# A four-layer graph network on eight cores: the second key block's edges of the third attention stay in PSUM

## What was changed

For the third layer alone (`EDGES_IN_BANK`), the edges of the second key block (m = 1) are written back into the bank they were read from, over the spread, and VectorE reads them there and writes the weights to the weight buffer; the first block stays as it was. The parts of a pair now always run first block first, for graph 3 too. VectorE waits ahead of each weight of the second block until all four edges of the pair are done, and the bank is free again when the four weights are done, not when the four edges are. The numbers of edges, weights and products stay. All four engines' lists are in a new order; the diff shows the parts of the lists around the third layer and the first line of GpSimd's.

```diff
--- before.py
+++ after.py
@@ -31,6 +31,7 @@
 FLOOR = 2.0 ** -80
 GV = P + 1
 NBLOCKS = 2
+EDGES_IN_BANK = (3,)
 DIRECT = (3,)
 GROUPS = ((0, 3), (3, 6), (6, 8))
 UNITS = [(g, nb) for g in range(3) for nb in range(NBLOCKS)]
@@ -54,50 +55,50 @@
     tensor="""
...
-        1:project2 3:aggregate2 0:values3 0:rows3 3:hidden2/1 3:hidden2/0 0:offsets3 1:turn_x3 2:turn_silu/0 0:turn_K3
-        1:rows3 2:turn_silu/1 2:project2 0:spread3/1 1:offsets3 3:turn_silu/0 0:spread3/0 3:turn_silu/1 3:project2
-        2:turn_x3 1:spread3/1 1:turn_K3 1:values3 2:rows3 0:attend3 2:offsets3 3:turn_x3 2:values3 1:spread3/0
-        0:turn_out3 3:rows3 2:turn_K3 2:spread3/1 3:offsets3 1:attend3 3:turn_K3 2:spread3/0 3:values3 1:turn_out3
-        3:spread3/1 3:spread3/0 2:attend3 2:turn_out3 3:attend3""",
...
+        2:hidden2/1 1:project2 3:aggregate2 0:rows3 0:values3 3:hidden2/1 3:hidden2/0 0:offsets3 1:turn_x3
+        2:turn_silu/0 0:turn_K3 1:rows3 2:turn_silu/1 2:project2 1:offsets3 0:spread3/1 3:turn_silu/0 3:turn_silu/1
+        1:values3 0:spread3/0 1:turn_K3 3:project2 2:turn_x3 1:spread3/1 2:rows3 0:attend3 3:turn_x3 2:offsets3
+        1:spread3/0 3:rows3 0:turn_out3 2:turn_K3 3:offsets3 2:spread3/1 2:spread3/0 1:attend3 3:turn_K3 2:values3
+        3:spread3/0 1:turn_out3 2:attend3 3:spread3/1 3:values3 2:turn_out3 3:attend3""",
     scalar="""
...
-        2:tanh2/1 3:squares/1 3:squares/0 1:x3_T 2:silu_T/0 0:factors3 0:exponentials3 2:silu_T/1 3:tanh2/0 3:tanh2/1
-        0:edges3/1 3:silu_T/0 3:silu_T/1 1:exponentials3 0:edges3/0 1:factors3 1:values3 2:x3_T 1:edges3/1 3:norm/D
-        0:out3_T 3:x3_T 2:exponentials3 2:values3 1:edges3/0 2:factors3 2:edges3/1 3:exponentials3 1:out3_T 2:edges3/0
...
+        3:squares/1 0:values3 3:squares/0 1:x3_T 0:exponentials3 2:silu_T/0 2:silu_T/1 3:tanh2/0 3:tanh2/1 0:factors3
+        0:edges3/1 3:silu_T/0 1:factors3 3:silu_T/1 1:exponentials3 0:edges3/0 2:x3_T 1:values3 1:edges3/1 3:norm/D
+        3:x3_T 0:out3_T 2:exponentials3 1:edges3/0 2:factors3 2:edges3/1 3:exponentials3 2:edges3/0 1:out3_T 2:values3
     vector="""
...
-        2:silu/0 1:norm/D 0:logits3 2:silu/1 1:kmax3 3:gate/0 3:gate/1 3:silu/0 2:residual2 1:logits3 3:silu/1
-        2:moments/D 0:weights3/1 2:norm/D 1:split3 3:residual2 3:moments/D 0:weights3/0 2:kmax3 1:weights3/1 2:logits3
-        0:normalise3 3:kmax3 1:weights3/0 3:logits3 2:weights3/1 0:moments/F 2:weights3/0 0:norm/F 1:normalise3
-        3:weights3/0 1:moments/F 3:weights3/1 2:normalise3 1:norm/F 2:residual3 3:normalise3 2:moments/F 3:residual3
-        3:moments/F 2:norm/F 3:norm/F""",
...
+        1:moments/D 2:gate/1 0:kmax3 2:silu/0 1:norm/D 0:logits3 2:silu/1 1:kmax3 3:gate/0 3:gate/1 3:silu/0
+        2:residual2 3:silu/1 1:logits3 2:moments/D 0:weights3/1 2:norm/D 1:split3 3:residual2 3:moments/D 0:weights3/0
+        2:kmax3 1:weights3/1 2:logits3 3:kmax3 0:normalise3 1:weights3/0 3:logits3 2:weights3/1 0:moments/F
+        2:weights3/0 0:norm/F 1:normalise3 3:weights3/0 1:moments/F 2:normalise3 3:weights3/1 2:residual3 1:norm/F
+        2:moments/F 3:normalise3 3:residual3 3:moments/F 2:norm/F 3:norm/F""",
     gpsimd="""
-        0:split0 0:own_terms 0:limits 0:x_terms 2:limits 1:x_terms 0:residual0 3:limits 0:rsqrt/T 0:bias_parts
...
+        0:split0 0:limits 0:x_terms 1:x_terms 0:residual0 2:limits 0:rsqrt/T 0:own_terms 2:x_terms 0:bias_parts
...
@@ -205,6 +206,8 @@
             return [(self.head_added, heads_added(g, UNITS[args[0]][0]))]
         if name in ("spread0", "spread3"):
             s = int(name[-1])
+            if s in EDGES_IN_BANK:
+                return [(self.weight_ready[s], NBLOCKS * PAIR * count("vector", f"weights{s}", g, *args))]
             return [(self.edge_done[s], NBLOCKS * PAIR * count("scalar", f"edges{s}", g, *args))]
         if name == "attend3" and g in DIRECT:
             return [(self.out3_read, g + 1)]
@@ -252,9 +255,16 @@
                 return done
 
 
+def in_bank(s, m):
+
+    return s in EDGES_IN_BANK and m == NBLOCKS - 1
+
+
 def parts(g, s, c):
 
     heads = range(PAIR * c, PAIR * (c + 1))
+    if s in EDGES_IN_BANK:
+        return [(h, m) for m in range(NBLOCKS) for h in heads]
     if s == 0 or g in DIRECT:
         return [(h, m) for h in heads for m in range(NBLOCKS)]
     return [(h, m) for m in range(NBLOCKS) for h in heads]
@@ -774,8 +784,9 @@
                             act.wait_ge(sig.out3T_done, g - 1)
                     for h, m in parts(g, s, c):
                         k, column = h - PAIR * c, head_column(g, s, h)
-                        nc.scalar.activation(weight_buffer[s][p][:, m, h, :],
-                                             bank(g, f"spread{s}", c)[:, k * N:(k + 1) * N], ACT.Relu,
+                        spread_row = bank(g, f"spread{s}", c)[:, k * N:(k + 1) * N]
+                        nc.scalar.activation(spread_row if in_bank(s, m) else weight_buffer[s][p][:, m, h, :],
+                                             spread_row, ACT.Relu,
                                              scale=E[s][p][:, m, column:column + 1],
                                              bias=minus_E2[s][p][:, m, column:column + 1]).then_inc(sig.edge_done[s], 1)
 
@@ -995,8 +1006,13 @@
                     dve.wait_ge(sig.limit_ready, g + 1)
                     for h, m in parts(g, s, c):
                         w, column = weight_buffer[s][p][:, m, h, :], head_column(g, s, h)
-                        dve.wait_ge(sig.edge_done[s], part_count("scalar", "edges", s, g, h, m))
-                        nc.vector.scalar_tensor_tensor(out=w, in0=w, scalar=E2[s][p][:, m, column:column + 1],
+                        if in_bank(s, m):
+                            dve.wait_ge(sig.edge_done[s], NB * PAIR * count("scalar", f"edges{s}", g, c))
+                        else:
+                            dve.wait_ge(sig.edge_done[s], part_count("scalar", "edges", s, g, h, m))
+                        k = h - PAIR * c
+                        edges = bank(g, f"spread{s}", c)[:, k * N:(k + 1) * N] if in_bank(s, m) else w
+                        nc.vector.scalar_tensor_tensor(out=w, in0=edges, scalar=E2[s][p][:, m, column:column + 1],
                                                        in1=limit[g][:, m, :], op0=ALU.add,
                                                        op1=ALU.min).then_inc(sig.weight_ready[s], 1)
```

More of the change, by code:

```diff
@@ L56 @@
     tensor="""
[L57 to L66, removed]
@@ L72 @@
-    scalar="""
[L73 to L79, removed]
-        2:tanh2/1 3:squares/1 3:squares/0 1:x3_T 2:silu_T/0 0:factors3 0:exponentials3 2:silu_T/1 3:tanh2/0 3:tanh2/1
-        0:edges3/1 3:silu_T/0 3:silu_T/1 1:exponentials3 0:edges3/0 1:factors3 1:values3 2:x3_T 1:edges3/1 3:norm/D
-        0:out3_T 3:x3_T 2:exponentials3 2:values3 1:edges3/0 2:factors3 2:edges3/1 3:exponentials3 1:out3_T 2:edges3/0
+        0:fold_qk 0:fold_qk3 0:rows0 0:fold_values/0 0:offsets0 0:fold_values/1 0:values/1 0:turn_K0 0:values/0
@@ new lines @@
+        0:spread0/1 0:spread0/0 0:values/3 0:values/2 0:spread0/2 0:fold_bias 1:values/1 0:attend/1 0:attend/0
+        1:values/3 0:spread0/3 1:spread0/0 0:attend/2 0:attend/3 1:values/0 1:spread0/3 0:attend/5 0:attend/4
+        1:spread0/1 2:values/1 2:values/0 1:values/2 1:spread0/2 2:values/2 2:spread0/3 1:attend/1 1:attend/0
+        2:spread0/0 2:spread0/1 1:attend/5 1:attend/2 1:attend/3 1:attend/4 0:aggregate1 3:values/1 3:values/0
+        0:hidden1 2:values/3 2:spread0/2 3:values/3 0:project1 3:spread0/3 2:attend/0 3:spread0/1 3:spread0/0
@@ new lines @@
+        2:attend/1 2:attend/2 2:attend/3 0:aggregate2 3:values/2 1:aggregate1 3:spread0/2 2:attend/4 1:hidden1
+        0:hidden2/0 2:attend/5 0:hidden2/1 3:attend/0 1:project1 3:attend/3 3:attend/1 3:attend/4 3:attend/5
+        3:attend/2 1:aggregate2 2:aggregate1 1:hidden2/1 2:hidden1 1:hidden2/0 0:turn_silu/0 2:project1 0:turn_silu/1
+        0:project2 3:aggregate1 2:aggregate2 1:turn_silu/1 3:hidden1 1:turn_silu/0 2:hidden2/0 3:project1 0:turn_x3
+        2:hidden2/1 1:project2 3:aggregate2 0:rows3 0:values3 3:hidden2/1 3:hidden2/0 0:offsets3 1:turn_x3
@@ new lines @@
+        2:turn_silu/0 0:turn_K3 1:rows3 2:turn_silu/1 2:project2 1:offsets3 0:spread3/1 3:turn_silu/0 3:turn_silu/1
+        1:values3 0:spread3/0 1:turn_K3 3:project2 2:turn_x3 1:spread3/1 2:rows3 0:attend3 3:turn_x3 2:offsets3
+        1:spread3/0 3:rows3 0:turn_out3 2:turn_K3 3:offsets3 2:spread3/1 2:spread3/0 1:attend3 3:turn_K3 2:values3
+        3:spread3/0 1:turn_out3 2:attend3 3:spread3/1 3:values3 2:turn_out3 3:attend3""",
+    scalar="""
+        0:value_weights/0 0:exponentials0 0:value_weights/1 0:values/1 0:factors0 0:values/0 0:edges0/0 0:edges0/1
+        0:edges0/2 0:values/3 0:values/2 1:values/1 0:edges0/3 1:values/3 1:edges0/0 1:edges0/3 1:values/0 1:edges0/1
+        2:values/1 0:tanh0 1:values/2 2:values/0 1:edges0/2 2:edges0/3 2:values/2 0:norm/T 2:edges0/0 2:edges0/1
```

(28 more changed lines are left out.)

## What the kernel has to compute

```python
def _L3_gnn_ref(x, adj, W, a):
    B, N, IN_DIM, OUT_DIM, H = (8, 512, 128, 128, 4)
    D = OUT_DIM // H
    ...
    h = jnp.einsum('bni,io->bno', x, W).reshape(x.shape[0], x.shape[1], H, D)
    h = h.transpose(0, 2, 1, 3)
    a1, a2 = (a[:, :D], a[:, D:])
    e_i = jnp.einsum('bhnd,hd->bhn', h, a1)
    e_j = jnp.einsum('bhmd,hd->bhm', h, a2)
    e = e_i[:, :, :, None] + e_j[:, :, None, :]
    e = jnp.where(e > 0, e, LRELU_SLOPE * e)
    e = jnp.where(adj[:, None, :, :] > 0, e, NEG_INF)
    attn = jax.nn.softmax(e, axis=-1)
    out = jnp.einsum('bhnm,bhmd->bhnd', attn, h)
    ...
x = _layernorm(x + _L0_gnn_ref(x, adj, ...), axis=-1)
x = _layernorm(x + _L1_gnn_ref(x, adj, ...), axis=-1)
x = _layernorm(x + _L2_gnn_ref(x, adj, ...), axis=-1)
x = _layernorm(x + _L3_gnn_ref(x, adj, ...), axis=-1)
```

## Baseline

| what | us |
|---|---|
| median of three runs | 131.01 (130.75 to 133.04) |
| the profiled execution | 132.83 |
| its span (slowest core, 2) | 130.7 |
| spans of all cores | 127.8 to 130.7 |
| TensorE (PE) busy | 118.5 (91%) |
| VectorE (DVE) busy | 106.7 (82%) |
| ScalarE (ACT) busy | 87.0 (67%) |
| GpSimd (POOL) busy | 49.4 (38%) |
| edges (L777, ACT), 96 of them | 46.2, 617 ns each |
| weights (L999, DVE), 96 of them | 41.1, 493 ns each |
| VectorE's wait ahead of weights for GpSimd's limits (L1126) | 3.0 |

### One profiled run, no edit

The page is one execution under the profiler, slowest core; times in us unless marked ns, Lnnn a source line. Parts: engine busy times, 40 slices in busy tenths (PEclk is TensorE's granted clock), DMA queues, the critical chain, the costliest instruction groups (busy, mean ns, idle before and its releaser), DMA issues.

```text
span 130.7 us, 2623 instructions; the slowest of 8 cores (127.8 to 130.7 us)
## 1 busy us (share of the span) xinstructions
PE 118.5 (91%) x793; PEld 92.2 (71%) x798; DVE 106.7 (82%) x365; ACT 87.0 (67%) x207; POOL 49.4 (38%) x88
## 2 busy tenths in 40 slices
PE   6997899999999999999999999999997799987900
PEld 2385754988599779986799779778586556656900
DVE  6602809999988999999999949758889996999881
ACT  4000399999999679996604574853899799899000
POOL 2000084130079605830397455134353225263340
PEclk9999999999999999999999999999999999999755
DMA  4899992000000000000000000000000000001012
GB/s 112 213 253 199 281 333 85 0 0 3 0 5 0 0 0 0 8 0 0 0 8 0 0 0 0 0 5 0 3 3 0 0 5 0 0 0 45 0 40 80
DMA packets 4573, 5.48 MB, mean 42 GB/s; under 512 B 336, under 2 KB 3920, under 8 KB 4560
## 3 DMA queue, kind: packets, MB, share of 16 engines
q1 hardware_dynamic: 4560, 5.32, 14.9%
HBM read 4.79 MB, written 0.52 MB: 41 GB/s over the span
## 4 chain that ended last, share of the span: by engine, by line
PE 58%; DVE 20%; DMA 7%; issue 5%; ACT 4%; SPq 2%; POOL 1%; POOLq 1%; DVEq 0%; ACTq 0%
PE bank L576 16%; DVE Wt L999 8%; PE bank L563 7%; DMA fpw_sb<-fpw 7%; PE bank L622 5%; DVE zsum L1021 5%; PE bank L588 4%; PE bank L684 3%; PE bank L668 3%; PE bank L545 3%; PE bank L640 3%; ACT Wt L777 2%; PE bank L613 2%; PE bank L630 2%; PE bank L523 2%
## 5 line engine op out<-in xcount | busy, mean ns | idle before, releaser
L777 ACT ACTIVATE Wt<-bank,minus_E,E 128x256 f32<-128x256 f32 x96 | 46.2, 617 | 0.3
L999 DVE SCALAR_TENSOR_TENSOR Wt<-Wt,E,limit 128x256 f32<-128x256 f32 x96 | 41.1, 493 | 3.2 <-POOL limit L1126 3.0
L576 PEld LDWEIGHTS bank<-G,Wt 128*128 128x128 f32 x256 | 29.8, 192 | 1.4 <-issue 1.3
L576 PE MATMUL bank<-G,Wt 128*128 128x129 f32 x256 | 30.4, 275 | 0.0
L1021 DVE SCALAR_TENSOR_TENSOR zsum<-bank,rden,zsum 128x128 f32<-128x128 f32 x56 | 15.5, 343 | 0.3
L563 PE MATMUL bank<-Wp,xT 128*128 128x512 f32 x32 | 15.5, 595 | 0.0
L1193 POOL TENSOR_TENSOR row_R<-row_R 64x256 f32<-64x256 f32 x4 | 3.0, 738 | 20.8 <-ACT row_R L749 20.8
L545 PE MATMUL bank<-row_R,select 96*128 96x256 bf16 (+1 forms) x48 | 8.8, 276 | 0.7 <-POOL row_R L1196 0.4
L733 ACT COPY G<-bank 128x512 f32<-128x512 f32 x16 | 8.8, 636 | 0.1
L622 PE MATMUL bank<-late_sb,agg2T 128*128 128x512 f32 x16 | 8.2, 592 | 0.1
L721 ACT COPY Wp<-bank 128x512 f32<-128x512 f32 x2 | 1.2, 576 | 10.5 <-PE bank L487 10.5
(11 more groups left out here) (149 smaller groups left out, 232.1 us busy)
## 6 DMA issues: line engine op xcount, KB each, us to landing
adjT<-adjT SPq DMA_DIRECT2D x4, 256.0 KB, 10.2
late_sb<-late SPq DMA_DIRECT2D x1, 833.0 KB, 12.1
rows_sb<-row_pack SPq DMA_DIRECT2D x1, 704.0 KB, 10.9
xT<-xT SPq DMA_DIRECT2D x4, 128.0 KB, 5.1
fpw_sb<-fpw SPq DMA_DIRECT2D x1, 512.0 KB, 9.1
x_in<-x SPq DMA_DIRECT2D x4, 128.0 KB, 9.9
out<-x SPq DMA_DIRECT2D x4, 128.0 KB, 1.8
fold_sb<-fold SPq DMA_DIRECT2D x1, 320.0 KB, 3.6
```

The lines of the kernel that those rows point to most:

```text
L576: mm = pe.matmul(out_bank[:, k:k + GV], Wt[p][:, m, h, n * P:(n + 1) * P], G[p][:, m, h, :], start=m == 0, stop=m == NB - 1)
L777: nc.scalar.activation(weight_buffer[s][p][:, m, h, :], bank(g, f"spread{s}", c)[:, k * N:(k + 1) * N], ACT.Relu, scale=E[s][p][:, m, colu ...
L999: nc.vector.scalar_tensor_tensor(out=w, in0=w, scalar=E2[s][p][:, m, column:column + 1], in1=limit[g][:, m, :], op0=ALU.add, op1=ALU.min). ...
```

## On the chip

Change in run time: -1.1%.

The changed kernel takes 130.17 us (median of 19 executions, 129.72 to 131.06); the kernel before, executed as often beside it, takes 132.41 us (130.71 to 135.12). The ratio is 0.9888 with a 95% interval of 0.9862 to 0.9914, so the change makes the kernel 1.1% faster. Every ratio here leaves out the executions that lie over 1.5% above the fastest of the same kernel (5 of these 19 of the kernel before, none of the changed one); the two medians, which keep them, differ by 1.7%. The 131.01 us of the first three executions lie low in that kernel's spread.

A forecast was written before the change was run, and what follows sets the result against it. ScalarE and VectorE were taken to bound the stretch where the change acts. From 131.0 us, minus 0.6 for ScalarE, plus 0.2 for waits, gave 130.6; minus 0.2 for contention gave 130.4 us, range 129.0 to 131.8.

The forecast's parts named there:

- counted nothing for the order: TensorE's work ahead of the last stage: TensorE is full there, so the new order can gain little; 0 us counted.
- The tail: After the last weights: 32 small products in 4.34 us, then norm and store, which the edit leaves alone.
- ScalarE's 0.6 us: Third layer: 16 ScalarE edge writes go to PSUM instead of SBUF, an estimated 0.04 us less each, 0.6 us gained.
- Less contention: Taken off the sum at its end, 130.6 to 130.4 us: a gain of 0.2 us.
- The price of the wait for whole pairs: Second-block weights wait for all four edges: up to 0.4 us a pair where VectorE had caught up; 0.2 us counted.
- The way to the slower side: Held banks and the wait for whole pairs stall spreads and attention products: four pairs at 0.42 us each, 132.7 us.
- VectorE's wait for GpSimd's first limits: VectorE's 3.0 us wait: asking for the limits earlier may take part of it, but TensorE is full behind; nothing counted.

## Afterwards

### Why the prediction held in its time and missed the cause

The forecast was 130.4 us, within 2%, and 130.17 us came, 1.1% less than before by the ratio. The time was hit by luck: the forecast took 0.6 us from a base of 131.0 us, while beside the changed kernel the kernel before took 132.41 us and 2.2 us went away, and the largest term of the forecast was not there.

**The main cause is the new order, above all the place of two TensorE steps.** The order without any edge in PSUM is 0.9% faster than before (ratio 0.991), the edges in PSUM in the old order 0.1% (0.9989, not distinguishable from none). Moving only the last graph's second spread and its values behind graph 2's products makes the old kernel 0.8% faster (0.9922), and taking that move back costs the new kernel 0.75 us (130.95 against 130.20 us). The forecast had counted nothing for the order, since TensorE is full ahead of the last stage. An undisturbed core does gain nothing by the order (one whose clock stays full until its last products are done: 116.51 against 116.54 us without the head, that is from the first product that needs the weights `fpw` to the end). But the metric is the slowest of eight cores, and the order takes the long spans away: 64 of 400 cores of the kernel before took 129.5 us or more (39 of 304 in the executions that the ratios keep), 2 of 96 with the order alone and none of 200 of the changed kernel. Between the slowest cores of the two profiled executions, 130.7 and 128.3 us, the 2.4 us are 0.65 in the head (up to the first `fpw` product), 0.74 on the way from there to the last products, 0.84 in the 32 last products and 0.17 behind them.

**The tail was taken as fixed, and it was not.** The forecast read the 32 last products, those of the last graph's attention, as 4.34 us that the edit leaves alone. On the undisturbed cores of the same execution they took 3.65 us, and on the worst 5.03, where the granted clock fell to 0.50, the 1.2 GHz level, 2.0 us after the first of them, with 0.77 us of idle TensorE just ahead of graph 2's transposition. With that idle time filled by the two moved steps they took at most 3.93 us on the sixteen profiled cores of the changed kernel. The clock falls in the end on every profiled core; with the idle time there the earliest falls came 1.8 and 2.0 us after the first of these products (the edges in PSUM alone, the kernel before), without it no earlier than 2.8 us. That is not all of it: in the new order with the two steps moved back, the idle time of 0.78 us was there and the earliest fall came at 2.9 us. The one row showed a cost that came from the state of the clock, and a look at the other cores would have told. The Trainium skill ("TensorE: Matmul & The Clock Gate", HAM oscillation — how this bites in real kernels) tells of a TensorE that waits, is throttled and starts its next work cold; here waits of 0.2 to 0.8 us each, spread over the stretch ahead, stood before the falls.

**How the move works is shown in part.** That idle time and the falling clock alone make the loss was tested with products of zeros in the gap: the last products then took at most 4.02 us on all eight profiled cores, but the kernel was only 0.3% faster, inside its uncertainty, and 11 of 96 cores were still slow. Its slowest profiled core had another fall, from 104.6 us on, behind 1.8 us of idle TensorE in 8; it made the way from the head to the last products 1.65 us longer and stood ahead of both the gap and the moved steps. One core of the kernel with the move had such a fall too and came to only 128.9 us, against 130.6: its `fpw` product started 1.15 us earlier, and it did not wait for the key maximum. In the new order TensorE's idle time ahead of that place is 1.0 to 1.1 us instead of 1.8, and none of 32 profiled cores fell there, against three of 32. That this is a part of the gain is likely but was not tested by itself, and the idle time does not decide it alone, as most cores with 1.8 us kept their clock. Why the move alone left no core at 129.5 us or more in eight executions of nine (the ninth took 151.3 us, with five such cores, and why is not known), where the filled gap left such cores in most of its own, is not settled.

**ScalarE's 0.6 us were not there.** The forecast estimated that an edge written to PSUM takes 0.04 us less. Its duration does fall, from 0.561 to 0.536 us in the last stage, but two edges take 0.91 us from start to start into the weight buffer and 0.90 to 0.91 into PSUM: the next instruction starts no earlier, so 16 of them give back under 0.1 us. The Trainium skill ("ScalarE: Activation LUTs", Step-by-step: what each stage is for) calls PSUM the lower-latency destination; the trace agrees for the duration, and the pace of a row of them is the same.

**Less contention was counted with 0.2 us, and is the only gain of the edit that the traces show.** Inside the new order the edges in PSUM bring 0.7 us by the medians (130.85 to 130.17 us; by the ratios to the kernel before, 0.991 and 0.9888, some 0.3 us, less than their uncertainty), and an undisturbed core shows 0.46 (116.51 to 116.05). VectorE's weights take 476 ns in either form, but only those with both tensors in SBUF were ever stretched, to 1.28 us (one such stays in the changed kernel), and GpSimd's subtraction for the last graph's factors, that ran beside them, fell from 1.40 to 0.61 us. TensorE had waited 0.85 us for its result, and no longer does. That this makes the gain was read from the traces and not tested by a run of its own. By the Trainium skill ("GPSIMD Engine Reference", Specifications) GpSimd contends for its SBUF interfaces with VectorE instructions that have two SBUF inputs; the trace agrees in both directions, 1.28 and 1.40 us against 0.48 and 0.61.

**The price of the wait for whole pairs was right in kind and size, but hung on the order.** The forecast put 0.4 us where VectorE had caught up. In the old order the edges in PSUM made the way to the last products 0.34 us longer, with waits of 0.23 and 0.39 us ahead of a pair of weights. In the new order VectorE never catches up (0.0 us idle ahead of the weights that read PSUM), and the price is nil. The way to the slower side, banks held too long, did not happen. VectorE's wait for GpSimd's first limits, for which the forecast counted nothing, went only from 3.0 to 2.7 us.

**The head helps late cores.** In the old order VectorE had four operations for the bias ahead of the key maximum, all waiting for `fpw`, in the new one two; where `fpw` came only as TensorE was nearly done with the products ahead, or later, TensorE waited 0.47 us more for the maximum. TensorE's timeline of a core with a late `fpw`, first before (core 2), then after (core 6):

```profile
12.78 1.13 PE L487 MATMUL bank<-fpw_sb,fold_sb 128*128 128x128 f32 x8 [0.83 <-DMA fpw_sb<-fpw]
14.38 0.35 PE L532 MATMUL bank<-kmax,signs 32*128 32x1 f32 x2 [0.47 <-DVE kmax L946]
```

```profile
12.13 1.13 PE L497 MATMUL bank<-fpw_sb,fold_sb 128*128 128x128 f32 x8 [1.20 <-DMA fpw_sb<-fpw]
13.19 0.38 PE L542 MATMUL bank<-kmax,signs 32*128 32x1 f32 x2
```

From the first of these rows to the last products the late core takes 107.01 us before (0.57 more than a core in time) and 106.27 after (0.09 more). Of the 32 profiled cores with the old order 14 waited so, three of them in the kernel before with its slowest one, and none of the 32 with the new. No run had this part alone.

### What to carry to other kernels

Where the metric is the slowest of several cores, read the spans and the granted clock of all of them first: a kernel whose typical core gains 0.4% can gain over 1% if its slow cores go. Put work into TensorE's waits near the end, where a fallen clock stretches what everything waits for; in the old order here two steps moved in one list gave 0.8%, and the rewrite of where the edges lie 0.1%. Zeros in the same wait did not do it, so measure the move and not only the clock. Judge a cheaper destination by the pace from start to start, and count what an operand in PSUM spares the neighbour engine.

### What the runs showed of the hardware that was not expected

- A weight beside GpSimd's work is not slowed by a small share: one took 1.28 us instead of 0.476, and GpSimd's 64x256 subtraction 1.40 us instead of 0.61. With one operand in PSUM the longest took 0.485 us on any profiled core.
- The cores of one execution run the same instructions, but the granted clock fell at different places: between 1.8 us (the 5.28 us case) and over 5 us (when they were long done) after the first of the last products, which took 3.65 to 5.28 us, and on a few cores also some 15 us earlier, behind idle time that their neighbours had too.
- Zero products in a gap kept the last products short (4.02 us at most) without making the kernel measurably faster.
